# A streamed DLRM tower: small operand in one transfer, half-size units in A2 and O2, T1 split around O2's column halves, second unit issued at once

### What is the reference?

```python
x_not = take(e, not_idx)                                 # e: (512, 8, 1024), gathered from 8 tables
t = tanh(relu(x_not @ Wn1 + bn1) @ Wn2 + bn2)            # N1, N2: 1024 x 1024
iv = e with t in the places not_idx
def pair_fuse(pairs, W1, b1, W2, b2):                    # W1: 2048 x 1024, W2: 1024 x 1024
    v = concatenate([iv[:, pairs[:, 0]], iv[:, pairs[:, 1]]], axis=-1)
    return relu(v @ W1 + b1) @ W2 + b2
and_out = pair_fuse(and_pairs, Wa1, ba1, Wa2, ba2)       # 2 pairs: A1, A2
or_out = pair_fuse(or_pairs, Wo1, bo1, Wo2, bo2)         # 1 pair: O1, O2
z = (and_out.sum(1) + or_out.sum(1) + einsum('bfh,f->bh', iv, remaining)) / count
h = concatenate([z, dense_ctx], axis=1)                  # (512, 1040)
h = maximum(h @ W_top1 + b_top1, 0)                      # T1: 1040 x 512
h = maximum(h @ W_top2 + b_top2, 0)                      # T2: 512 x 256
y = h @ W_top3
```

### Which lines change?

The biases reach SBUF in one transfer of 12 rows, where there were two of 6 rows behind a memset. The second unit of the stream is issued at once; the third and fourth wait for gathers 0 and 1. The ring goes by columns instead of by places, with the same 9 MB, and units are used in the order of the stream. A2's last 1 MB units and O2's first column half come in half units. O2's second column half is cut into two quarters of 256 columns, with half of T1 between them; z is read out, transposed and multiplied in three parts. T2 is now last in the stream, in two units. T1's product with the small operand moves ahead of A2, and T2's bias goes into the activation. At the start ScalarE takes two of VectorE's copies and the first scaling of the rest, and VectorE adds its further parts earlier.

```diff
+A2_PARTS = ((0, KH), (4, 2), (6, 2))
...
-         + by_rows("a2", HALVES)
-         + [("o2", 0, KH, 0, BANK), ("o2", KH, KH, 0, BANK), ("o2", 0, 2, BANK, BANK), ("o2", 2, 2, BANK, BANK)]
-         + [("t2", 0, D1 // P, 0, D2)]
-         + [("o2", 4, 2, BANK, BANK), ("o2", 6, 2, BANK, BANK)]
-         + [("t1", k, n, 0, D1) for k, n in ((0, 2), (2, 2), (4, 2), (6, 1), (7, 1))])
+         + by_rows("a2", A2_PARTS)
+         + [("o2", k, 2, 0, BANK) for k in (0, 2, 4, 6)]
+         + [("o2", 0, KH, BANK, BANK // 2), ("o2", KH, KH, BANK, BANK // 2)]
+         + [("t1", 0, 2, 0, D1), ("t1", 2, 2, 0, D1)]
+         + [("o2", k, n, BANK + BANK // 2, BANK // 2) for k, n in ((0, 4), (4, 2), (6, 2))]
+         + [("t1", 4, 2, 0, D1), ("t1", 6, 1, 0, D1), ("t1", 7, 1, 0, D1), ("t2", 0, 2, 0, D2), ("t2", 2, 2, 0, D2)])
...
+U_Z = (U_O2 + 3, U_O2 + 5, SPLIT[-1])
+Z_PARTS = ((0, 4), (4, 2), (6, 2))
...
-RAW_RING = 9
-HI_RING = 4
+RAW_COLUMNS = 9 * UNIT
+HI_COLUMNS = 4 * UNIT
+IN_FLIGHT = 16
...
+def ring_places(units, columns):
...
@@ sync: the stream
-                if u in (1, 2):
-                    sp.wait_ge(rows_in[u - 1], 16)
-                if u >= RAW_RING:
-                    sp.wait_ge(unit_used, USED[u - RAW_RING])
+                if u in (2, 3):
+                    sp.wait_ge(rows_in[u - 2], 16)
+                after = max(RAW_AFTER[u], u - IN_FLIGHT + 1)
+                if after > 0:
+                    sp.wait_ge(unit_used, after)
...
@@ gpsimd
-            pool.memset(extras_raw[0:LO_AT, :], 0.0).then_inc(extras_zero, 1)
...
@@ tensor, between the units of O1
+                if i == 5:
+                    pe.wait_ge(top_in, 16)
...
+                    for f in range(D1 // P):
+                        pe.matmul(h1_ps[f], top_sb[:, T_1 + f * P:T_1 + (f + 1) * P], top_sb[:, T_IN:T_IN + R], start=f % 2 == 0, stop=False)
...
@@ tensor, the end
-            o2_unit(U_O2)
-            o2_unit(U_O2 + 1, True)
-            o2_unit(U_O2 + 2)
-            for f in range(D2 // P):
-                pe.matmul(h2_ps[f], top_sb[:, T_2 + f * P:T_2 + (f + 1) * P], top_sb[:, T_IN:T_IN + R], start=f == 0, stop=False)
-            pe.wait_ge(z_rows, 1)
-            summed_transposes(sums[0][0], rows_a[:, 0:BANK], z_tp)
-            o2_unit(U_O2 + 3)
-            o2_unit(U_T2 + 1)
-            o2_unit(U_T2 + 2, True)
-            for u in range(U_T1, N_UNIT):
...
+            for u in range(U_O2, U_Z[1]):
+                o2_unit(u)
+            z_transposes(0)
+            o2_unit(U_Z[1])
+            pe.wait_ge(z_set, 1)
+            t1_unit(U_T1).then_inc(unit_used, 1)
+            t1_unit(U_T1 + 1).then_inc(unit_used, 1)
+            z_transposes(1)
+            for u in range(U_T1 + 2, U_Z[2] + 1):
+                o2_unit(u)
+            pe.wait_ge(z_set, 2)
+            t1_unit(U_Z[2] + 1).then_inc(unit_used, 1)
+            z_transposes(2)
+            pe.wait_ge(z_set, 3)
+            t1_unit(U_T2 - 2).then_inc(unit_used, 1)
+            t1_unit(U_T2 - 1).then_inc(h1_done, 1)
+            for u in (U_T2, U_T2 + 1):
...
@@ scalar, the start
-            act.dma_start(extras_raw[LO_AT:EK, :], extras).then_inc(extras_in, 16)
-            act.wait_ge(extras_zero, 1)
-            act.dma_start(extras_raw[0:EXTRA_ROWS, :], extras).then_inc(extras_in, 16)
+            act.dma_start(extras_raw[:], extras).then_inc(extras_in, 16)
...
             for g in range(NG):
-                act.wait_ge(emb_tp, 2 * g + 1)
-                act.copy(entries[:, halved(0), 2 * g:2 * g + 2, :].rearrange("p k j b -> p k (j b)"),
-                         tps[g % 2][:, halved(0), :]).then_inc(emb_set[0], 1)
+                for h in range(2 if g < 2 else 1):
+                    act.wait_ge(emb_tp, 2 * g + h + 1)
+                    act.copy(entries[:, halved(h), 2 * g:2 * g + 2, :].rearrange("p k j b -> p k (j b)"),
+                             tps[g % 2][:, halved(h), :]).then_inc(emb_set[h], 1)
+                if g == 0:
+                    act.wait_ge(rest_weights, 1)
+                    act.activation(rest[:], rest[:], ACT.Copy, scale=w_rest[:, 0:1]).then_inc(rest_added, 1)
...
@@ scalar, the end
             act.wait_ge(h2_done, 1)
-            act.activation(h2[:], tps[1][:, KH, :].rearrange("p (f b) -> p f b", f=2), ACT.Relu).then_inc(h2_set, 1)
+            for f in range(D2 // P):
+                act.activation(h2[:, f, :], h2_ps[f], ACT.Relu, bias=con[:, C_B2 + f:C_B2 + f + 1]).then_inc(h2_set, 1)
...
@@ vector, the start
-            dve.tensor_tensor(ex[LO_AT:EK, :], extras_raw[LO_AT:EK, 0:X_W], ex[LO_AT:EK, :].bitcast(F32),
-                              ALU.subtract).then_inc(extras_lo, 1)
+            dve.scalar_tensor_tensor(out=ex[:], in0=ex_hi[:].bitcast(F32), scalar=extras_raw[:, X_LESS:X_LESS + 1],
+                                     in1=extras_raw[:, 0:X_W], op0=ALU.mult, op1=ALU.add).then_inc(extras_lo, 1)
             weights_lo(0)
-            for g in range(NG):
+            add_rest(1)
+            for g in range(2, NG):
...
+                if g == 2:
+                    add_rest(2)
...
@@ vector, the end
-            z_read_out(0, USED[U_O2 + 1])
-            weights_lo(U_O2 + 3)
-            weights_lo(U_T2 + 1)
-            weights_lo(U_T2 + 2)
-            z_read_out(1, USED[U_T2 + 2])
+            z_read_out(0)
+            weights_lo(U_Z[1])
+            z_read_out(1)
+            for u in range(U_T1 + 2, U_Z[2] + 1):
+                weights_lo(u)
+            z_read_out(2)
```

More of the change, by code:

```diff
@@ L45 @@
 U_N1, U_N2, U_A1, U_O1, U_A2, U_O2, U_T1, U_T2 = FIRST.values()
[L47 to L51, removed]
-RAW_RING = 9
-HI_RING = 4
+SPLIT = [u for u in range(N_UNIT) if UNITS[u][0] not in ("t1", "t2")]
+U_Z = (U_O2 + 3, U_O2 + 5, SPLIT[-1])
+Z_PARTS = ((0, 4), (4, 2), (6, 2))
+UNIT = KHUNIT = KH * BANK
+RAW_COLUMNS = 9 * UNIT
+HI_COLUMNS = 4 * UNIT
+IN_FLIGHT = 16
 TOP_AT = 20
@@ L62, in unit_columns @@
     return UNITS[u][2] * UNITS[u][4]
+def ring_places(units, columns):
+    at, after, head = {}, {}, 0
+    for u in units:
+        n = unit_columns(u)
+        if head + n > columns:
+            head = 0
+        at[u] = head
+        after[u] = max([v + 1 for v in at if v != u and at[v] < head + n and head < at[v] + unit_columns(v)], default=0)
+        head += n
+    return at, after
+RAW_AT, RAW_AFTER = ring_places(range(N_UNIT), RAW_COLUMNS)
+HI_AT, HI_AFTER = ring_places(SPLIT, HI_COLUMNS)
 B_N1, B_N2, B_A1, B_O1, B_A2, B_O2 = range(6)
@@ L68 @@
 N_SEL = 5
-EXTRA_ROWS = 6
-LO_AT = 32
-EK = LO_AT + EXTRA_ROWS
+N_BIAS = 6
+EK = 2 * N_BIAS
 X_W = H
 X_TIMES = X_W
-X_COLS = X_TIMES + 2 * N_SEL
+X_LESS = X_TIMES + 2 * N_SEL
+X_COLS = X_LESS + 1
 TOP_K = DC + 1
-T_1, T_2, T_IN = 0, D1, D1 + D2
+T_1, T_IN = 0, D1
 T_COLS = T_IN + R
@@ L88 @@
 C_W3 = C_SECOND + 1
-C_COLS = C_W3 + D2 // P
+C_B2 = C_W3 + D2 // P
+C_COLS = C_B2 + D2 // P
 WARM_UP = 36
@@ L112, in area @@
             return at
[L114 to L117, removed]
+        at_ring = area(RAW_COLUMNS * 4)
+        w_raw = place("w_raw", [P, RAW_COLUMNS], F32, at_ring)
+        w_lo = place("w_lo", [P, RAW_COLUMNS], F32R, at_ring)
+        w_hi = place("w_hi", [P, HI_COLUMNS], F32R)
         at_x, at_hid = area(2 * H * 4), area(2 * H * 4)
@@ L184, in program @@
         sums = [[t[:, h * KH:h * KH + KH // 2, :].rearrange("p k (j b) -> p (k j) b", j=2) for h in range(2)] for t in tps]
-        h1_ps = [acc[1][:, (f // 2) * BANK + f % 2 * R:(f // 2) * BANK + f % 2 * R + R] for f in range(D1 // P)]
-        h2_ps = [tps[1][:, KH, f * R:f * R + R] for f in range(D2 // P)]
-        y_ps = tps[1][0:1, 0, 0:R]
+        h1_ps = [tps[1][:, f // 2 * KH, f % 2 * R:f % 2 * R + R] for f in range(D1 // P)]
+        z_ps = [acc[0][:, 0:BANK], acc[0][:, BANK:BANK + BANK // 2], acc[1][:, 0:BANK // 2]]
+        z_tps = [tps[0][:, 0:2, :].rearrange("p k (j b) -> p (k j) b", j=2), tps[0][:, KH, :].rearrange("p (k b) -> p k b", k=2),
+                 tps[0][:, 2, :].rearrange("p (k b) -> p k b", k=2)]
+        h2_ps = [acc[1][:, BANK + f * R:BANK + f * R + R] for f in range(D2 // P)]
+        y_ps = acc[1][0:1, BANK // 2:BANK // 2 + R]
         ident = con[:, C_IDENT:C_IDENT + P]
@@ L200, in program @@
         ints_in, consts_in, top_in = sem("ints_in"), sem("consts_in"), sem("top_in")
-        extras_zero, extras_in = sem("extras_zero"), sem("extras_in")
-        raw_in = [sem(f"raw_in{i}") for i in range(RAW_RING)]
+        extras_in = sem("extras_in")
+        raw_in = [sem(f"raw_in{i}") for i in range(IN_FLIGHT)]
         hi_set, lo_set, unit_used = sem("hi_set"), sem("lo_set"), sem("unit_used")
@@ L228, in _ @@
                 n = unit_columns(u)
-                if u in (1, 2):
-                    sp.wait_ge(rows_in[u - 1], 16)
-                if u >= RAW_RING:
-                    sp.wait_ge(unit_used, USED[u - RAW_RING])
-                sp.dma_start(w_raw[:, u % RAW_RING, 0:n],
```

(180 more changed lines are left out.)

59 lines of the change are left out of this document (31 added, 28 removed).

### What does the profiler show before the change?

How to read it: one execution, slowest core, us unless ns; L and a number is a source line. 1 busy time by engine, 2 the same in 40 slices (tenths; PEclk the granted TensorE clock), 3 DMA queues, 4 the chain that set the end, 5 groups by cost and what they waited for, 6 DMA issues and landing times.

```text
span 132.0 us, 1545 instructions; the slowest of 8 cores (130.0 to 132.0 us)
## 1 busy us (share of the span) xinstructions
PE 112.4 (85%) x558; PEld 89.1 (67%) x558; DVE 95.7 (73%) x97; ACT 79.5 (60%) x76; POOL 5.3 (4%) x9
## 2 busy tenths in 40 slices
PE   0896289998579999999999999966698797999993
PEld 0885176886457877888887788644357674769992
DVE  0920956986889789999999999679785978972000
ACT  3037529648798689898577834565669577350111
POOL 3560000000000000000000000000000000000000
PEclk9999965899999999999999999999999999999999
DMA  6799999999999999999999999999999999980000
GB/s 71 211 288 315 325 310 343 360 353 315 365 350 333 355 343 348 333 340 335 360 350 330 345 356 329 353 330 325 313 335 320 308 340 351 353 267 32 0 0 0
DMA packets 6674, 38.58 MB, mean 292 GB/s; under 512 B 879, under 2 KB 1007, under 8 KB 2828
## 3 DMA queue, kind: packets, MB, share of 16 engines
q1 hardware_dynamic: 5922, 36.24, 81.9%
q0 software_dynamic: 576, 2.10, 5.2%
q10 hardware_dynamic: 170, 0.15, 0.6%
HBM read 38.49 MB, written 0.00 MB: 292 GB/s over the span
## 4 chain that ended last, share of the span: by engine, by line
DMA 49%; PE 38%; ACT 4%; DVE 3%; issue 3%; SPq 2%; POOL 0%; POOLq 0%
DMA w_raw<-stream 42%; PE acc L265 18%; PE acc L272 10%; PE acc L405 5%; DMA e_rows<-table,e_idx 5%; ACT w_hi L434 3%; DVE w_lo L553 3%; DMA ints_i<-ints 2%; SPq L234 2%; PE tps L414 2%; PE acc L276 1%; PE tps L280 1%; PE tps L285 1%; ACT hid L474 0%; PE tps L419 0%
## 5 line engine op out<-in xcount | busy, mean ns | idle before, releaser
L553 DVE TENSOR_TENSOR w_lo<-w_raw,w_hi 128x2048 fp32r<-128x2048 f32 (+1 forms) x34 | 73.5, 2164 | 12.9 <-ACT w_hi L434 12.8
L434 ACT CAST w_hi<-w_raw 128x2048 fp32r<-128x2048 f32 (+1 forms) x34 | 61.5, 1807 | 22.8 <-DMA w_raw<-stream 22.2
L272 PE MATMUL acc<-w_lo,or 128*128 128x512 f32 x48 | 14.0, 406 | 4.7 <-DVE w_lo L553 4.7
L272 PEld LDWEIGHTS acc<-w_lo,or 128*128 128x128 f32 x48 | 8.5, 188 | 8.8 <-DVE w_lo L553 7.2
L265 PE MATMUL acc<-w_hi,or 128*128 128x512 f32 x48 | 13.9, 404 | 0.1
L265 PEld LDWEIGHTS acc<-w_hi,or 128*128 128x128 f32 x48 | 8.5, 188 | 2.5 <-issue 0.8
L280 PE MATMUL tps<-con,e_rows 128*128 128x128 f32 x32 | 5.4, 324 | 4.7 <-DVE entries L626 2.1
L265 PE MATMUL acc<-w_hi,x 128*128 128x512 f32 x32 | 9.2, 427 | 0.0
L265 PE MATMUL acc<-w_hi,hid 128*128 128x512 f32 x32 | 8.5, 401 | 0.8 <-ACT hid L474 0.8
L290 PE MATMUL tps<-con 128*128 128x128 f32 x36 | 5.7, 335 | 3.9 <-DMA con<-consts 3.9
L265 PE MATMUL acc<-w_hi,and_first 128*128 128x512 f32 x32 | 8.5, 397 | 0.0
(11 more groups left out here) (100 smaller groups left out, 121.1 us busy)
## 6 DMA issues: line engine op xcount, KB each, us to landing
w_raw<-stream SPq DMA_DIRECT2D x30, 1024.0 KB, 18.0
w_raw<-stream SPq DMA_DIRECT2D x8, 512.0 KB, 16.9
w_raw<-stream SPq DMA_DIRECT2D x2, 256.0 KB, 7.4
con<-consts ACTq DMA_DIRECT2D x1, 101.5 KB, 3.1
e_rows<-table,e_idx POOLq DMA_INDIRECT x4, 7.1
top_sb<-top SPq DMA_DIRECT2D x1, 55.2 KB
extras_raw<-extras ACTq DMA_DIRECT2D x2, 24.2 KB
ints_i<-ints SPq DMA_DIRECT2D x1, 8.5 KB, 2.5
```

Of the source, the lines that this page charges most:

```text
L272: ins = pe.matmul(dst, x_of(i), w_lo[:, u % RAW_RING, i * n:(i + 1) * n], start=False, stop=stop and i == tiles - 1)
L434: act.copy(w_hi[:, split_no(u) % HI_RING, 0:n], w_raw[:, u % RAW_RING, 0:n]).then_inc(hi_set, 1)
L553: dve.tensor_tensor(w_lo[:, u % RAW_RING, 0:n], w_raw[:, u % RAW_RING, 0:n], w_hi[:, split_no(u) % HI_RING, 0:n].bitcast(F32), ALU.subtrac ...
```

### What were the times without the change?

| what | us |
|---|---|
| timed runs, median (lowest to highest) | 140.87 (133.87 to 140.94) |
| the profiled execution's own time | 133.79 |
| its span, first to last instruction, slowest core | 132.0 |
| spans of the eight cores | 130.0 to 132.0 |
| busy PE / DVE / ACT | 112.4 / 95.7 / 79.5 |
| moved by DMA | 38.58 MB, mean 292 GB/s |
| largest shares of the chain that ended last | DMA 49%, PE 38% |

### What was expected?

The prediction took the weight stream to bound the middle and a serial tail the end after O2. Tail about -4.2, head -1.0 and T1's misfit +0.5 gave -4.7 us: 133.8 to about 129.1 us, range 126.2 to 132.4.

### What happened to the run time?

Faster: a run takes 1.2% less time than it did.

| what | before | after |
|---|---|---|
| the profiled execution's own time, us | 133.79 | 132.61 |
| its span, slowest core, us | 132.0 | 130.7 |
| spans of the eight cores, us | 130.0 to 132.0 | 126.8 to 130.7 |
| mean of the eight spans, us | 131.2 | 128.9 |
| timed runs, median (lowest to highest), us | 137.55 (133.87 to 140.94) | 132.56 (132.27 to 140.02) |

The ratio of after to before is 0.988, with a 95% interval of 0.984 to 0.993: faster by 1.2%, where 129.1 us and more than 2% were forecast.

A forecast was written before the change was run, and what follows sets the result against it.

The forecast's parts named there:

- place +1.5: Weight stream: 1.5 MB instead of 2 MB behind the last O2 unit lands it later, by up to 1.5 us.
- early issue -1.0: Head: issuing the second unit at once fills the first 10 us, 1.2 to 1.8 us of stream, 1.0 counted as kept.
- split and low pass -1.4: Last O2 unit: with half the columns, split and low pass fall from 3.04 to an estimated 1.6 us.
- T1 in front +0.5: TensorE before the end: T1's earlier 3.5 us must fit into its waits; 0.5 us charged for what does not.
- from there to T2: Behind the last low pass: 32 T1 entries instead of 64, -3.55 us; two z tiles transposed instead of four, about -0.45.
- the tail: Serial work after the last O2 unit, through T1, z transposes, T2, activation, output product and store; forecast sum about -4.2 us.
- The rival that the later gathers push everything back: Head: second unit delays all gathers, first layer starts some 8 us later, run takes 137 us; slower by over 2%: chance 0.04.

### Why was the prediction wrong on the size?

The kernel became faster by 1.2% (0.984 to 0.993), not by the 3.5% forecast; the execution measured took 132.6 us and the range ended at 132.4. The direction was right, and so was the place where time would be won: behind O2.

The words used here: O2, T1 and T2 are the last three layers. ScalarE and VectorE split each O2 unit into a rounded half and a remainder, and the multiplication by the remainder is the low pass. The main cause of the small gain: moving half of T1 shortened the work behind O2 by 3.4 us (from the first T1 product behind O2 to T2, 8.2 us before and 4.7 after), but O2's end, which was to come earlier, came 0.6 us later in the mean of the cores (118.6 against 119.2 us); and on the slowest core T2 ran at the lower clock and took 1.4 us longer. With T1 put wholly behind O2 again, O2 ended 1.2 us earlier and the stretch to T2 grew by 3.0 us, yet the kernel lost only 0.8 to 1.3.

The forecast terms beside what was measured, in us, from the profiled executions of the two kernels:

| term | forecast | mean of the cores | slowest core |
|---|---|---|---|
| the last O2 unit lands | +0.5 (place +1.5, early issue -1.0) | +0.9 | +0.5 |
| from there to the first T1 product behind O2 | -0.9 (split and low pass -1.4, T1 in front +0.5) | -0.3 | 0.0 |
| from there to T2 | -4.0 | -3.4 | -3.4 |
| T2 | 0 | +0.3 | +1.4 |
| behind T2 | 0 | +0.2 | +0.2 |
| in the sum of the tail, but in none of its terms | -0.3 | | |
| together | -4.7 | -2.3 | -1.3 |

The last row but one is a slip: the terms given for the tail add up to -3.9, the sum given was -4.2.

Step by step, with the means of the eight cores:

- The second unit, issued at once, was to fill the empty 22% of the first 10 us, and 1.0 us of that was to be kept. This step failed as a reading. The share of 0.78 was 2 us at 0.04 in which hardly a byte moved, and 8 us at 0.96; it was taken for room. The last unit of the stream landed 0.45 us earlier than before, not 1.0. And with the second and third unit held again, on one chip with the changed kernel, the stream ended at 121.56 us against 121.51: the second unit had come 6.5 us earlier, the third 0.5, the last no earlier. The times differ by 0.9 us (0.990 against 0.983 of the kernel before, with intervals that overlap); in the profiled pair the difference is T2 at the lower clock on three cores of one and none of the other. The gathers do land later: the first layer begins at 22.8 us instead of 20.1.
- The last O2 unit, with half the columns, was to cost 1.4 us less from split to low pass: mis-sized. Where it was split alone that took 1.6 us from ScalarE's start instead of 2.3, and its low pass 0.4 instead of 0.7, so 1.0 less. On five of eight cores the last three units landed so close (0.6 to 0.7 us apart) that ScalarE split them without a wait (2.09 us) and VectorE wrote the last remainder 3.5 us after the first of them was begun and 2.2 to 2.3 us after the last had landed; on the other three it was 1.6 to 1.7. In the mean the last remainder was written at 118.2 us, before at 118.0.
- The last O2 unit was to stand nearer the end of the stream, +1.5: about right, 1.3 us (it landed 4.4 us before the end of the stream, where it was 5.7).
- T1's early 3.5 us were to fit into waits of TensorE but for 0.5: about right. With nearly all of that work left out, the last low pass followed the last remainder by 0.1 us on the cores that kept the clock, with it by 0.74, so it costs 0.6.
- Half of T1 and two transposes of z were to leave the stretch behind O2, -4.0: measured -3.4. Most of what is missing is the hand-over of the last part of z, 0.35 us in which TensorE waits for ScalarE's copy.
- The clock of TensorE was not in the prediction at all, and it is the largest miss on the slowest core. On two of eight cores the granted clock was 0.50 in T2, which then took 3.2 to 3.3 us in place of 1.97; one of them was the slowest. Without it that core would have ended near 129.2 us by estimate, and the slowest would be one at 129.6: 1.1 us of the time. The fall itself is measured; its cause is open. On the slowest core it came at 124.9 us, after TensorE had had no wait over 0.4 us since 111 us; before it stood T1's first half (products of 64 columns, from 114.0 us), O2's last quarter (256 columns, 117.9 to 120.0 us) and then products of 64 columns alone. Of the profiled executions with all of T1's work, the four with half of it in front of O2's last quarter (the changed kernel twice, the kernel with held units twice) had the slow T2 on 8 of 32 cores, and the two with T1 wholly behind O2 on none of 16, though there products of 64 columns stood alone for 10 us to the end of T2. That points at the early half of T1, but the count is small. Twelve products of 512 columns put in between cost 3.4 us; T2 was fast on all cores, but so it was in the changed kernel beside it, so they tell nothing. The Trainium skill ("TensorE: Matmul & The Clock Gate", "HAM oscillation — how this bites in real kernels") tells how a wait for data between groups of matmuls throttles the clock for the next group. This case agrees with T1's first half left out: on the slowest core TensorE stood 2.15 us, the clock went to 0.50 in that wait, the next 16 entries of T1 took 3.51 us where they take 1.90, and the time was 137.3 us. In the changed kernel the clock fell while the engine was busy, so the wait is not the whole of it here.

The rival that the later gathers push everything back, to 137 us, did not happen: the first layer starts 2.7 us late, but at 109 us the chain of waits stands at a transfer of weights again, as it did before at 116.

### What carries over to other kernels?

A step moved ahead of the last streamed layer takes its weights with it: count what the stream brings in front of the last unit, not only what TensorE does behind it. Read a busy share below one by its parts before counting it as room; start-up averages to the same number. A transfer issued earlier into a full stream changes the order of what lands, not the end: here the second unit came 6.5 us earlier and the last one 0.05. And work that is taken away from TensorE next to the end of a kernel can cost more than it saves, when the wait that it leaves lets the clock fall.

### What was not expected of the hardware?

- Eight cores with the same program ended between 126.8 and 130.7 us (the kernel before: between 130.0 and 132.0), and one of them decides the time. Most of that is the stream: the last O2 unit landed at 114.6 us on the core that ended at 126.8 and at 117.7 us on one that ended at 129.6. The lower clock in T2 added 1.2 and 1.4 us on two others and made one of these the slowest.
- Taking 3 us of T1's work away made the kernel slower: 137.3 us on a chip whose kernel before took 134.8, where the changed kernel took 132.6 us on one whose kernel before took 134.1. The slowest core alone shows it; four of the eight kept the clock and ended between 127.7 and 129.8 us.
- Three units that land 0.6 to 0.7 us apart queue up at the split (1.05, 0.61 and 0.61 us on ScalarE, 1.23, 0.68 and 0.68 on VectorE), so making the last unit smaller won 0.6 us between its landing and its remainder (2.6 to 2.0, mean of the cores).
